# Five one-hot pieces built on ScalarE, four late tables in the last tile, and a new order of work in a DLRM tower kernel

**Profile.** How to read it: one execution, slowest core, us unless ns; L and a number is a source line. 1 busy time by engine, 2 the same in 40 slices (tenths; PEclk the granted TensorE clock), 3 DMA queues, 4 the chain that set the end, 5 groups by cost and what they waited for, 6 DMA issues and landing times.

```text
span 114.7 us, 3522 instructions
## 1 busy us (share of the span) xinstructions
PE 100.4 (88%) x1549; PEld 80.3 (70%) x1549; DVE 72.6 (63%) x148; ACT 41.9 (37%) x65; POOL 66.9 (58%) x72
## 2 busy tenths in 40 slices
PE   5999999999789997049999999999959999957972
PEld 2344468778467866049899998998759999756960
DVE  4699999999999996019999399997006000050000
ACT  2237052731994253200277722244310623203121
POOL 0777777776777777767777677777777400000000
PEclk9999999999999999855999999999999999999999
DMA  3981239999937259422236112112212100000000
GB/s 88 343 337 50 66 100 349 389 382 384 292 123 237 86 184 289 148 57 54 64 65 260 47 46 70 50 31 66 54 46 71 49 0 6 6 0 6 0 0 1
DMA packets 5529, 14.04 MB, mean 122 GB/s; under 512 B 1725, under 2 KB 1981, under 8 KB 5514
## 3 DMA queue, kind: packets, MB, share of 16 engines
q1 hardware_dynamic: 3026, 9.00, 22.8%
q0 software_dynamic: 2176, 4.46, 13.9%
q10 hardware_dynamic: 312, 0.35, 1.0%
HBM read 13.81 MB, written 0.00 MB: 120 GB/s over the span
## 4 chain that ended last, share of the span: by engine, by line
PE 50%; POOL 24%; issue 15%; DMA 6%; ACT 3%; DVE 0%
POOL gathered L203 24%; PE ps_ring L241 14%; PE ps_gram L269 10%; PE ps_ring L288 9%; PE ps_ring L297 7%; PE ps_ring L254 5%; DMA gathered<-table,rows 4%; PE ps_ring L285 3%; DMA numbers_sb<-numbers 2%; ACT h L519 1%; PE ps_ring L305 1%; PE ps_ring L277 1%; ACT h L513 1%; ACT features L502 0%; PE ps_ids L221 0%
## 5 line engine op out<-in xcount | busy, mean ns | idle before, releaser
L203 POOL DMA_INDIRECT gathered<-table,rows x68 | 66.7, 981 | 23.3 <-issue 20.4
L402 DVE TENSOR_TENSOR one_hot<-ps_ids,numbers_sb 128x512 fp32r<-128x512 f32 (+1 forms) x54 | 46.1, 915 | 2.9 <-PE ps_ring L241 1.9
L241 PE MATMUL ps_ring<-one_hot,high 128*128 128x256 f32 (+1 forms) x100 | 32.8, 348 | 0.4 <-ACT features L495 0.4
L241 PE MATMUL ps_ring<-one_hot,low 128*128 128x256 f32 (+1 forms) x100 | 31.6, 336 | 0.0
L241 PEld LDWEIGHTS ps_ring<-one_hot,high 128*128 128x128 f32 x100 | 20.1, 201 | 3.1 <-issue 0.7
L241 PEld LDWEIGHTS ps_ring<-one_hot,low 128*128 128x128 f32 x100 | 20.1, 201 | 1.5
L495 ACT COPY features<-ps_ring 128x512 f32<-128x512 f32 (+1 forms) x12 | 11.2, 930 | 25.6 <-PE ps_ring L241 25.6
L419 DVE STREAM_TRANSPOSE blocks<-ps_gram 128x832 f32<-128x832 f32 x4 | 4.2, 1046 | 24.9 <-PE ps_gram L269 24.9
L269 PE MATMUL ps_gram<-features 128*27 128x26 f32 x1024 | 12.9, 194 | 6.4 <-issue 5.5
L413 DVE TENSOR_TENSOR low<-raw,high 128x256 fp32r<-128x256 f32 x50 | 17.6, 415 | 0.0
L490 ACT CAST high<-raw 128x1280 fp32r<-128x1280 f32 (+1 forms) x11 | 12.9, 1177 | 12.0 <-DMA raw<-hot_table 12.0
(11 more groups left out here) (27 smaller groups left out, 44.8 us busy)
## 6 DMA issues: line engine op xcount, KB each, us to landing
raw<-hot_table SPq DMA_DIRECT2D x6, 640.0 KB, 4.7
raw<-hot_table SPq DMA_DIRECT2D x6, 512.0 KB, 5.1
gathered<-table,rows POOLq DMA_INDIRECT x68, 3.2
w_pairs_sb<-w_pairs SPq DMA_DIRECT2D x3, 256.0 KB, 7.1
w_sb<-w_top SPq DMA_DIRECT2D x1, 512.0 KB
dense_sb<-dense_t ACTq DMA_DIRECT2D x1, 256.0 KB, 6.0
w_dense<-w_dense_a SPq DMA_DIRECT2D x1, 256.0 KB, 5.0
w_dense<-w_dense_b SPq DMA_DIRECT2D x1, 256.0 KB, 5.3
```

Of the source, the lines that this page charges most:

```text
L203: pool.indirect_dma_start(out=gathered[c % CHUNK_BUFFERS][:, k, :], out_offset=None, in_=table, in_offset=bass.IndirectOffsetOnAxis(ap=row ...
L241: last = nc.tensor.matmul(bank[:, 0:WIDTH[k]], part[:, b, :], wanted.bitcast(F32) if k < WHOLE else wanted, start=(b == 0 and part is part ...
L402: nc.vector.tensor_tensor(one_hot[:, n % ONE_HOTS, :, 0:WIDTH[k]], ps_ids[f % ID_BANKS][:, at:at + WIDTH[k]].unsqueeze(1).to_broadcast(shape),
```

**Old kernel.**

| what | value |
|---|---|
| time, median of 3 runs | 115.86 us (115.83 to 116.2) |
| profiled execution, own time / span | 116.56 us / 114.7 us |
| granted TensorE clock, mean of that execution | 0.97 |
| TensorE matmul busy | 100.4 us (88%) |
| TensorE weight load busy | 80.3 us (70%) |
| VectorE busy | 72.6 us (63%) |
| GpSimd busy | 66.9 us (58%) |
| ScalarE busy | 41.9 us (37%) |
| chain that ended last | TensorE 50%, GpSimd 24%, issue 15%, DMA 6%, ScalarE 3% |

**Task.**

```python
e = jnp.stack([tbl_0[ids[:, 0]], ..., tbl_25[ids[:, 25]]], axis=1)     # 512 x 26 x 128
combined = concatenate([dense[:, None, :], e], axis=1)                  # 512 x 27 x 128
interactions = einsum('bfd,bgd->bfg', combined, combined)
z = concatenate([dense, interactions[:, iu, ju]], axis=1)               # pairs f < g: 351
h = concatenate([z, dense], axis=1)                                     # 607 columns
h = maximum(h @ W_top1 + b_top1, 0)                                     # 512
h = maximum(h @ W_top2 + b_top2, 0)                                     # 256
y = h @ W_top3                                                          # 512 x 1
```

**Modification.** For each of the hot tables 1 to 5 the fourth one-hot piece (`ACT_PIECE`) is built by ScalarE from a broadcast load of the ids, as relu(1 - |row - id|); VectorE skips it. In the last tile the last four tables are "late": chunk 7 has five gathers, and two more fetch the late tables (32 samples each). Its gram is first taken over 23 slots, its pairs are packed by a list of their own with weights of their own (`w_last`), and a small gram, transpose and turn add the late tables. The last tile's first layer runs in the two id banks, its dense part early, and its units are halved between ScalarE and VectorE. Every gram chunk is issued in two halves, the third layer gives a column of samples instead of a row, and `RESULTS` and the lists of all engines are in a new order.

```diff
+ACT_PIECE = {1: 3, 2: 3, 3: 3, 4: 3, 5: 3}
+WIDE_IDS = 3
+LATE = 4
+EARLY_SLOTS = SLOTS - LATE
+LATE_GATHERS = 2
-GATHERS = [(SPARSE - FIRST_COLD[c]) // 2 for c in range(CHUNKS)]
+GATHERS = [(SPARSE - FIRST_COLD[c] - (LATE if c == CHUNKS - 1 else 0)) // 2 for c in range(CHUNKS)] + [LATE_GATHERS]
+LAST_PACKS = [(1, 2, 2), (3, 2, 4)] + [(g, 1, g) for g in range(5, EARLY_SLOTS)]
...
             def load_table(k):
...
+                if k in ACT_PIECE:
+                    i = ACT_PIECES.index(FIRST_PIECE[k] + ACT_PIECE[k])
+                    if i >= WIDE_IDS:
+                        sp.wait_ge(distance_ready, i - WIDE_IDS + 1)
+                    sp.dma_start(wide_ids[i % WIDE_IDS][:, :], hot_ids[k:k + 1, :].to_broadcast([P, BATCH])
+                                 ).then_inc(wide_ids_loaded[k], 16)
...
+            for q in range(PAIR_TILES):
+                sp.dma_start(w_last_sb[:, q, :], w_last[:, q]).then_inc(w_last_loaded, 16)
...
+            def gram(c, part):
...
+                there = EARLY_SLOTS if c == CHUNKS - 1 else SLOTS
+                for i in range(16 * h + 8 * part, 16 * h + 8 * part + 8):
...
+            def last_gram(m):
+                pe.wait_ge(blocks_turned, TILES)
+                pe.wait_ge(emptied, through(("turn", CHUNKS, m)))
+                for i in range(16 + 8 * m, 24 + 8 * m):
+                    for j in range(QUAD):
+                        slots = features[:, BATCH - TILE + 32 * j + i, :]
+                        last = nc.tensor.matmul(ps_gram[32 * j:32 * j + SLOTS, i * 32 + EARLY_COLS:i * 32 + COLS],
+                                                slots, slots[:, EARLY_SLOTS:SLOTS], start=True, stop=True)
+                last.then_inc(gram_done, 1)
...
-                    last = nc.tensor.matmul(bank[0:1, 0:TILE], w3_sb[:, k:k + 1], h2[:, k, :],
+                    last = nc.tensor.matmul(bank[:, 0:1], h2[:, k, :], w3_sb[:, k:k + 1],
...
             # TensorE's list
-            hot(0)
+            hot(0, spread_between=1)
+            spread(2)
+            hot(1)
+            spread(3)
...
+            hot(5)
+            hot(6)
+            gram(0, 0)
+            spread(7)
+            gram(0, 1)
+            turn(1, 2)
+            turn(2, 0)
+            turn(2, 1)
+            spread(8)
+            gram(1, 0)
+            turn(2, 2)
+            hot(7)
+            gram(1, 1)
+            hot(8)
...
+            gram(6, 1)
+            gram(7, 0)
+            turn(8, 0)
+            gram(7, 1)
+            turn(8, 1)
             second_layer(2)
-            turn_pairs(3)
-            first_layer(3)
+            last_gram(0)
+            last_gram(1)
+            turn_last_pairs()
             third_layer(2)
-            second_layer(3)
-            third_layer(3)
+            turn_last_blocks()
+            last_pairs_layer()
+            last_first_layer()
+            last_second_layer()
+            last_third_layer()
...
             # VectorE
+                    if n in ACT_PIECES:
+                        continue
...
             turn_blocks(3)
-            pack(3)
+            pack_last()
+            turn_last()
+            last_units()
...
             # ScalarE
+            def make_one_hot_piece(k, p):
...
+                for b in range(2):
+                    last = nc.scalar.activation(distance[:, b, 0:WIDTH[k]], wide_ids[i % WIDE_IDS][:, FIRST_SAMPLE[k]:BATCH],
+                                                ACT.Abs, bias=row_of[BLOCKS[k]][:, 2 * p + b:2 * p + b + 1], scale=-1.0)
...
+                nc.scalar.activation(one_hot[:, n % ONE_HOTS, :, 0:WIDTH[k]], distance[:, :, 0:WIDTH[k]],
+                                     ACT.Relu, bias=ones[:, 0:1], scale=-1.0).then_inc(act_one_hot_ready, 1)
```

More of the change, by code:

```diff
@@ L142, in dlrm_tower @@
         one_hot_ready = sem("one_hot_ready")
+        wide_ids_loaded = {k: sem(f"wide_ids_loaded{k}") for k in ACT_PIECE}
+        act_one_hot_ready = sem("act_one_hot_ready")
+        distance_ready = sem("distance_ready")
+        ones_ready = sem("ones_ready")
         high_ready = sem("high_ready")
@@ L159, in through, with pieces_by_act, wait_for_piece, wait_for_room @@
             return NUMBER[result] + 1
+        def pieces_by_act(n):
+            return sum(m <= n for m in ACT_PIECES)
+        def wait_for_piece(engine, n):
+            if n in ACT_PIECES:
+                engine.wait_ge(act_one_hot_ready, pieces_by_act(n))
+            else:
+                engine.wait_ge(one_hot_ready, n + 1 - pieces_by_act(n))
+        def wait_for_room(engine, n):
+            if n >= ONE_HOTS:
+                before = max(i for i in range(HOT) if FIRST_PIECE[i] <= n - ONE_HOTS)
+                if n - ONE_HOTS == FIRST_PIECE[before] + PIECES[before] - 1:
+                    engine.wait_ge(filled, through(("hot", before)))
+                else:
+                    engine.wait_ge(one_hot_read, n - ONE_HOTS + 1 - before)
         def last_of(c):
@@ L196, in _ @@
             pool.wait_ge(rows_ready, 1)
-            for c in range(CHUNKS):
+            for c in range(CHUNKS + 1):
                 if c >= CHUNK_BUFFERS:
@@ L248, in hot @@
                         last.then_inc(one_hot_read, 1)
+                    if b == 1 and spread_between is not None:
+                        spread(spread_between)
             def turn(c, g):
@@ L256, in turn @@
                 last.then_inc(filled, 1)
-            def gram(c):
+            def gram(c, part):
                 t, h = c // 2, c % 2
-                if h == 0 and t >= 1:
+                if h == 0 and part == 0 and t >= 1:
                     pe.wait_ge(blocks_turned, t)
@@ L304, in third_layer, with last_layer_part @@
                 for k in range(N2):
-                    last = nc.tensor.matmul(bank[0:1, 0:TILE], w3_sb[:, k:k + 1], h2[:, k, :],
+                    last = nc.tensor.matmul(bank[:, 0:1], h2[:, k, :], w3_sb[:, k:k + 1],
+                                            start=(k == 0), stop=(k == N2 - 1))
+                last.then_inc(filled, 1)
+            def last_layer_part(half, weights, units, first=False):
+                for n in range(2):
+                    hidden = (2 * half + n) * P
+                    last = nc.tensor.matmul(ps_ids[half][:, n * TILE:(n + 1) * TILE], weights[:, hidden:hidden + P], units,
+                                            start=(first and n == 0), stop=True, skip_group_check=True)
+                return last
@@ new lines, in last_dense, with turn_last_pairs @@
+            def last_dense():
+                pe.wait_ge(one_hot_ready, sum(PIECES) - len(ACT_PIECES))
+                for half in range(2):
+                    last_layer_part(half, w_dense[:, 0, :], dense_sb[:, BATCH - TILE:BATCH], first=True)
+            def turn_last_pairs():
+                bank = bank_for(("pairs", TILES - 1))
+                pe.wait_ge(last_packed, 1)
+                for q in range(2):
+                    last = nc.tensor.transpose(bank[:, q * P:(q + 1) * P], packed_last[:, q * P:(q + 1) * P], ident[:, :])
+                last.then_inc(filled, 1)
@@ new lines, in turn_last_blocks, with last_pairs_layer @@
+            def turn_last_blocks():
+                bank = bank_for(("pairs", TILES))
+                pe.wait_ge(last_turned, 1)
+                nc.tensor.transpose(bank[:, 0:P], blocks[:, EARLY_COLS:COLS, :].rearrange("p g f -> p (g f)"),
+                                    ident[:, :]).then_inc(filled, 1)
+            def last_pairs_layer():
+                pe.wait_ge(w_last_loaded, 16 * PAIR_TILES)
+                pe.wait_ge(emptied, through(("pairs", TILES - 1)))
+                for q in range(2):
+                    for half in range(2):
+                        last_layer_part(half, w_last_sb[:, q, :], pairs[:, q, :])
@@ new lines, in last_first_layer, with last_second_layer @@
+            def last_first_layer():
+                pe.wait_ge(emptied, through(("pairs", TILES)))
+                for half in range(2):
+                    last_layer_part(half, w_last_sb[:, 2, :], pairs[:, 2, :]).then_inc(last_first, 1)
+            def last_second_layer():
+                for k in range(N1):
+                    if k % 2 == 0:
+                        pe.wait_ge(last_units_dve if k else last_units_act, 1)
+                    for n in range(N2):
+                        last = nc.tensor.matmul(ps_gram[:, n * BANK:n * BANK + TILE], w2_sb[:, k, n * P:(n + 1) * P],
+                                                h1[:, k, :], start=(k == 0), stop=(k == N1 - 1))
+                        if k == N1 - 1:
+                            last.then_inc(last_second, 1)
@@ L306, in third_layer, with last_third_layer @@
+            def last_third_layer():
+                bank = bank_for(("third", TILES - 1))
+                for k in range(N2):
+                    pe.wait_ge(last_units2_dve if k else last_units2_act, 1)
+                    last = nc.tensor.matmul(bank[:, 0:1], h2[:, k, :], w3_sb[:, k:k + 1],
```

(78 more changed lines are left out.)

200 lines of the change are left out of this document (118 added, 82 removed).

**Estimate beforehand.** The prediction took TensorE to bound the kernel, nearly gapless except where VectorE paces it and in one stall. It summed 115.9 - 3.5 - 2.0 - 2.3 = 108.1 us, with a range of 104.0 to 112.5 us.

**Outcome.** Run time went down by 4.5%.

The changed kernel took 112.11 us (median of 4 runs, 110.97 to 113.79), the kernel before 116.03 us (4 runs, 115.83 to 117.4). The ratio is 0.955 with a 95% interval of 0.942 to 0.968: faster by about 4.5%. That ratio leaves out disturbed runs, so for the changed kernel it rests on 110.97 and 111.24 us, while its profiled execution took 112.98 us with a span of 111.2 us.

The account below looks back on a forecast made before the run.

Parts of the forecast that it names:

- Tensor engine bounds the kernel: Whole kernel: TensorE works almost without a gap, except where VectorE paces it (about 30 to 45 us) and in one stall.
- 3.5 us by taking five pieces from VectorE: Early part: five wide pieces, about 5.8 us, leave VectorE; 3.5 us of that was to shorten TensorE's path.
- The price on ScalarE: Early part: five one-hot pieces bounded at about 3.5 us each on ScalarE, taken by its idle time.
- 2.0 us from the stall and the clock behind it: Mid-gram: 4.44 us standstill plus 1.8 us from the clock; halved grams were to return a third of 6.2 us.
- 2.3 us from the tail: Last gram's end to last copy, 13.1 us: dense part and tile 2's second layer leave, units halved; 2.3 us off.
- The 20 packing copies: Tail: small copies that come in; falling on the path was part of the slower case, about 117 us, chance 0.07 slower.
- The floor: Gathers keep pace and number, ending just after 90 us; kernel hardly ends before 102 us; not binding at the forecast.

**Why the prediction was right in its direction and half right in its size.**

**Main cause.** TensorE waits less. In the profiled executions its waits for instructions fell from 6.84 to 3.52 us and its waits for ScalarE from 3.07 to 0.33 us; the small gram that was added takes 1.3 us of it back. What brings the gain is the new order of work with the grams in halves, together with the pieces on ScalarE. The new order without the pieces took 115.6 us, the pieces in the old order 116.8 us, both together 112.1 us, neither about 116.0 us (the changed kernel was measured in a set of its own; the kernel before came to 115.8 to 116.2 us in every set). With the pieces and the new order kept, but the halves of each gram put back to back, the kernel took 115.9 us. So by the medians each is a condition of the other's, and they don't add. The loss from whole grams stands by the fastest runs too (114.5 against 111.0 us); that from taking the pieces away is between 2.2 us (fastest runs, 113.2 against 111.0 us) and 3.5 us (medians), so the new order may be worth something by itself. About half of the 2.7 us less waiting for ScalarE is in the tail (1.7 us of such waits before, 0.3 us now) and comes with the last tile's rework, which shows no gain of its own. The third layer's column form was not tried alone; TensorE's time by kinds of work has 0.8 us less for third layers.

**Tensor engine bounds the kernel: right, with little room.** The chain is TensorE's for 67% of the span, and no wait at the end is for a gather. But in the shortest profiled execution, 108.6 us, that of the changed kernel with the old last tile, the chain runs through GpSimd's gathers for 59%, and TensorE waited 2.1 us for one at 90.9 us.

**3.5 us by taking five pieces from VectorE: the size fits by luck, the step failed.** The prediction took it that VectorE paces TensorE between 30 and 45 us. It didn't: with the pieces moved alone, in the old order, the kernel was unchanged (ratio 1.006, 0.999 to 1.012), and in the trace of before VectorE ends none of TensorE's longer waits in that stretch; ScalarE's ring copies (0.3 to 0.4 us each) and a gather (0.4 us) do. VectorE was busy for 14.95 of these 15 us and yet a little ahead. Its relief is worth 2.2 to 3.5 us only in the new order, which asks for tables 6 to 8 earlier; 1.3 to 3.7 us in a second pair of kernels, where VectorE's subtracts are spread between the pieces. Full busy time was read as pace, without the waits that say who releases whom. The price on ScalarE was put too high: a piece took 2.6 us, not 3.5 us. That ScalarE's idle time takes it was right in the changed kernel, but it hangs on the place: with a piece behind a step that waits for a late table, TensorE stood still for 8.5 us and the kernel took 121.15 us.

**2.0 us from the stall and the clock behind it: too small for the waits, wrong for the clock.** A third of 6.2 us was expected back. Instruction waits fell by 3.3 us in all, and the longest from 4.44 to 1.40 us. The stall had been long because table loads were in the way: with two loads moved behind it, in the kernel before, it was 1.37 us. In the changed kernel no load is under way when the block of instructions with that number is fetched: the transfer begins 1.5 us after the block before it is started, instead of 4.8 us, and TensorE waits 0.2 us for it. But the kernel with the loads moved still took 116.1 us, so removing one stall by itself brought no clear gain: TensorE met late gathers and further instruction waits. And the clock was not won. In both profiled executions it was at half speed, 1.2 GHz, for 6.8 us; before, 2.3 us of that fell into the stall and cost nothing, in the changed kernel all of it fell on work. (In the other three executions of the changed kernel the mean granted clock was 0.984 or 0.985, so half as long at 1.2 GHz.) What makes it fall is open. Every fall within the eleven traces began during a wait of TensorE or up to 1.5 us after its end, but many waits were followed by none: after 1.40 us in the changed kernel it fell, after 1.37 us in the kernel with the loads moved it did not.

That the "issue" waits are waits for instructions, the traces show: there are 34 of over 0.25 us in the eleven traces, all end at the first matmul behind a record of TensorE whose number is a multiple of 256 away from the others', and 1.2 to 1.5 us after an instruction transfer of 16 KB has ended. The Trainium skill, page "Runtime: NRT & Kernel Launch", section "Instruction fetch mechanics", says that instructions are refilled in blocks of 16 KiB, 256 instructions, and that crossing a block is mostly hidden. The trace agrees with the first: the profile page of the kernel before shows 12 instruction transfers, 0.20 MB, and TensorE's stalls of 4.44, 1.08 and 1.32 us end at its records 705, 2241 and 3009 (weight loads, matmuls and semaphore records counted from 0), which are 6 and 3 times 256 apart. It doesn't agree with the second: half a tile's gram runs through 256 instructions in 1.2 to 2.0 us, while 3.6 us passed between the start of one block and the next one being ready with no load in the way.

**2.3 us from the tail: not there.** From the end of the last gram chunk to the last copy it was 13.1 us before and 12.8 us after. The prediction had the dense part and the second layer of tile 2 leave this stretch. The dense part did (8 records, 0.9 us, at 76.8 us now). The second layer did not: in both orders it stands right behind the last gram chunk, as the diff shows, and that was misread. The kernel before, then the changed one:

```profile
100.05 0.31 PE ps_ring L297
...
101.67 1.95 PE ps_ring L297 x15
```

```profile
96.81 1.79 PE ps_ring L370 x16
```

The waits for ScalarE did go, as forecast. But the small gram came in with 1.3 us of work and an instruction wait of 0.87 us, and the clock fell in the stretch behind, so 24 first-layer records took 4.42 us, 184 ns each, where the same kind took 112 ns each (0.67 us for six) elsewhere. With the last tile put back as it was, the kernel took 113.5 us, 1.4 us more, with its fastest run 0.6 us below the changed kernel's; in the pair with spread subtracts it took 117.8 us, 1.4 us less: no gain that the runs show. The 20 packing copies were no cost on the path: 1.60 us in all, beside 8 copies with 0.9 us.

**The floor: right that it doesn't bind, wrong that the gathers keep their pace.** The last gather issue ended at 91.7 us, 1.3 us later than before, since one issue took 3.45 us instead of 0.94 us.

**The sum.** 3.5 + 2.0 + 2.3 = 7.8 us was forecast; 3.9 us came between the medians, 5.2 us by the ratio of 0.955. The 112.1 us lies at the very end of the range, 0.4 us inside its upper bound. The terms were added as if independent. The tail's 2.3 us is what is missing whole; of the other two, the first is near for the wrong reason, and the second was too small for the waits and had the clock in it, which gave nothing back.

**What to carry to other kernels.**

An engine that is busy all the time need not set the pace: look at what ends the waits of the engine on the path, and test the offload alone, since it may be worth nothing until the order of work uses it. Then read the list of steps itself for what leaves the tail: a layer that was taken to leave it had not moved. Where many tiny matmuls follow each other, put other work between short groups of them, and keep large loads away from the places where the next instruction block is fetched (here that shortened one stall by 3.1 us and, alone, not the kernel). VectorE's runs of operations with both inputs in SBUF and GpSimd's gathers belong apart in time.

**What the runs showed of the hardware that was not expected.**

GpSimd's gather issues are held up by runs of VectorE subtracts, to the end of the run. The changed kernel, GpSimd and then VectorE (start us, us):

```profile
55.65 0.94 POOL L261 DMA_INDIRECT gathered<-table,rows  x1 [0.30 <-issue]
56.90 3.45 POOL L261 DMA_INDIRECT gathered<-table,rows  x1 [0.30 <-issue]
...
56.10 3.43 DVE L555 TENSOR_TENSOR low<-raw,high 128x256 fp32r<-128x256 f32 x10
```

And the changed kernel with the pieces back on VectorE:

```profile
46.09 4.04 POOL L261 DMA_INDIRECT gathered<-table,rows  x1 [0.30 <-issue]
...
45.88 3.44 DVE L555 TENSOR_TENSOR low<-raw,high 128x256 fp32r<-128x256 f32 x10
```

The first long issue ends at 60.34 us, 0.82 us after the last subtract (59.52 us), the second at 50.13 us, 0.82 us after 49.31 us. Over the traces of all eleven kernels there are 21 issues longer than 1.45 us; all began inside a run of operations with two SBUF inputs, and all ended 0.81 or 0.82 us after its end. Not every issue is caught: the two runs of ten in the kernel with the old last tile held none for longer than 1.17 us, and what decides it the traces don't show. With the subtracts spread one by one an issue that met one took up to 1.25 us; the longest, 1.62 us, met a run of three. The hold-ups differ between executions that run the same program up to then: the kernel before had none in the run of ten at 38.5 us, and the one with two table loads moved, which is the same program up to 40 us, had one of 3.8 us at 38.7 us and TensorE waited 2.5 us more for gathers in all. That is a likely source of spread between the executions of one kernel. It is not the only one: with the subtracts spread, three kernels still varied by 1.7, 3.1 and 4.9 us.

The Trainium skill, page "SBUF — State Buffer", section "SBUF: two separate sides", has a port pair that VectorE and GpSimd share under an exclusive lock, taken too by a VectorE operation with two SBUF inputs (against a GpSimd operation that reads SBUF), and held for one whole instruction. The traces agree that such operations stop GpSimd; but the hold-up lasts over up to ten instructions, in issues of 3.45 to 4.04 us, not over one of 0.42 us.
